# Two gated layers: GpSimd's residual sums by blocks after the second half's norm, and the next block's first products ahead of a block's second projection

## What was changed

The counters `ff_x_summed` and `ff_x_biased` count four blocks instead of one operation. GpSimd waits for `step(10)`, the last step of the second half's norm, instead of `heven(1)`, and then adds block by block. VectorE waits for the block's own `biased` count before each sum. On TensorE the twelve product steps are one loop, and the second projection of block b is issued after step 3b+3, the first of the next block; VectorE's multiplications and sums follow the same order. ScalarE loads the GELU's table before its last scaling of the norm instead of just before the first GELU.

```diff
--- before.py
+++ after.py
@@ -2455,8 +2455,8 @@
         self.YF = wk(10240, 2048).rearrange("p (s j f) -> p s j f", s=4, j=4)
         self.xt = ShiftedTranspose(k)
         self.kept = k.counter("x_kept_back", 16) if l else None
-        self.summed = k.counter("ff_x_summed", 1) if l else None
-        self.biased = k.counter("x_biased", 1)
+        self.summed = k.counter("ff_x_summed", 4) if l else None
+        self.biased = k.counter("ff_x_biased", 4)
         self.back = k.counter("ff_turned_back", 4)
         self.stats = k.counter("ff_stats", 32)
         self.step = k.counter("ff_steps", 10)
@@ -2492,12 +2492,13 @@
             m.then_inc(self.back.sem)
         self.pe_turn(e, 0)
         self.pe_turn(e, 1)
-        self.pe_block(e, 0)
-        self.pe_turn(e, 2)
-        self.pe_block(e, 1)
-        self.pe_turn(e, 3)
-        self.pe_block(e, 2)
-        self.pe_block(e, 3)
+        for n in range(12):
+            if n in (3, 6):
+                self.pe_turn(e, n // 3 + 1)
+            self.pe_hidden(e, n)
+            if n in (3, 6, 9):
+                self.pe_out(e, n // 3 - 1)
+        self.pe_out(e, 3)
 
     def pe_turn(self, e, b):
 
@@ -2509,21 +2510,24 @@
             m = e.transpose(PS[:, 6 + b % 2, j * 128:(j + 1) * 128], self.YF[:, b, j, :], k.eye)
         m.then_inc(self.turn.sem)
 
-    def pe_block(self, e, b):
+    def pe_hidden(self, e, n):
+
+        k, b, (off, w_) = self.k, n // 3, BLK3[n % 3]
+        s_ = slice(b * 512, (b + 1) * 512)
+        if n % 3 == 0:
+            e.wait_ge(*(self.hodd if b % 2 else self.heven)(b // 2 + 1))
+        elif n == 1:
+            e.wait_ge(*self.even(2))
+            e.wait_ge(*self.odd(2))
+        if n >= 2:
+            e.wait_ge(*self.gelu(n - 1))
+        e.matmul(k.bank(self.bank_of(2 * n), p1=w_), self.w1[:, HID2 + off:HID2 + off + w_], self.HN[:, s_], start=True, stop=True).then_inc(self.gate.sem)
+        if n >= 2:
+            e.wait_ge(*self.gated(n - 1))
+        e.matmul(k.bank(self.bank_of(2 * n + 1), p1=w_), self.w1[:, off:off + w_], self.HN[:, s_], start=True, stop=True).then_inc(self.value.sem)
+
+    def pe_out(self, e, b):
         k, PS = self.k, self.k.PS
-        s_ = slice(b * 512, (b + 1) * 512)
-        e.wait_ge(*(self.hodd if b % 2 else self.heven)(b // 2 + 1))
-        for kb, (off, w_) in enumerate(BLK3):
-            n = 3 * b + kb
-            if n == 1:
-                e.wait_ge(*self.even(2))
-                e.wait_ge(*self.odd(2))
-            if n >= 2:
-                e.wait_ge(*self.gelu(n - 1))
-            e.matmul(k.bank(self.bank_of(2 * n), p1=w_), self.w1[:, HID2 + off:HID2 + off + w_], self.HN[:, s_], start=True, stop=True).then_inc(self.gate.sem)
-            if n >= 2:
-                e.wait_ge(*self.gated(n - 1))
-            e.matmul(k.bank(self.bank_of(2 * n + 1), p1=w_), self.w1[:, off:off + w_], self.HN[:, s_], start=True, stop=True).then_inc(self.value.sem)
         e.wait_ge(*self.gated(3 * b + 3))
         if b >= 2:
             e.wait_ge(*(self.ln.added if self.ln else self.added)(b - 1))
@@ -2542,6 +2546,7 @@
         self.act_scale(e, 1)
         self.act_in(e, 0)
         self.act_logs(e, 1)
+        e.preload_act_table_set("gelu_and_others")
         self.act_scale(e, 3)
         for n in range(12):
             kb = n % 3
@@ -2600,28 +2605,35 @@
         self.dve_inverses(e, 1)
         self.dve_scale(e, 2)
         self.dve_in(e, 1)
-        for b in range(NB):
-            if b >= 2:
-                e.wait_ge(*self.out(b - 1))
-            for kb, (off, w_) in enumerate(BLK3):
-                n = 3 * b + kb
-                e.wait_ge(*self.value(n + 1))
-                e.wait_ge(*self.gelu(n + 1))
-                e.scalar_tensor_tensor(out=self.FH[b % 2][0:w_, kb, :], in0=k.bank(self.bank_of(2 * n + 1), p1=w_), scalar=c("fb1", l * 6 + kb, l * 6 + kb + 1, p1=w_), in1=self.GE[n % 3][0:w_, :], op0=ALU.add, op1=ALU.mult).then_inc(self.gated.sem)
-            if not b:
-                e.wait_ge(*self.biased(1))
-            if self.ln and b == 3:
-                self.ln.dve_first(e)
-                self.ln.dve_scale_first(e)
-            e.wait_ge(*self.out(b + 1))
-            pv = four(PS[:, b % 2, :])
-            if self.ln:
-                self.ln.dve(e, b, pv)
-            else:
-                xs = k.X[:, 4 * b:4 * b + 4, :]
-                e.tensor_tensor(xs, pv, xs, ALU.add).then_inc(self.added.sem)
-            if b == 1:
+        for n in range(12):
+            self.dve_gate(e, n)
+            if n in (3, 6, 9):
+                self.dve_sum(e, n // 3 - 1)
+            if n == 6:
                 self.dve_in(e, 3)
+        if self.ln:
+            self.ln.dve_first(e)
+            self.ln.dve_scale_first(e)
+        self.dve_sum(e, 3)
+
+    def dve_gate(self, e, n):
+        k, l, b, kb = self.k, self.l, n // 3, n % 3
+        w_ = BLK3[kb][1]
+        if b >= 2 and not kb:
+            e.wait_ge(*self.out(b - 1))
+        e.wait_ge(*self.value(n + 1))
+        e.wait_ge(*self.gelu(n + 1))
+        e.scalar_tensor_tensor(out=self.FH[b % 2][0:w_, kb, :], in0=k.bank(self.bank_of(2 * n + 1), p1=w_), scalar=k.c("fb1", l * 6 + kb, l * 6 + kb + 1, p1=w_), in1=self.GE[n % 3][0:w_, :], op0=ALU.add, op1=ALU.mult).then_inc(self.gated.sem)
+
+    def dve_sum(self, e, b):
+        k = self.k
+        pv, xs = four(k.PS[:, b % 2, :]), k.X[:, 4 * b:4 * b + 4, :]
+        e.wait_ge(*self.biased(b + 1))
+        e.wait_ge(*self.out(b + 1))
+        if self.ln:
+            self.ln.dve(e, b, pv)
+        else:
+            e.tensor_tensor(xs, pv, xs, ALU.add).then_inc(self.added.sem)
 
     def dve_stats(self, e, b):
 
@@ -2664,13 +2676,16 @@
             self.const.pool(e)
             e.wait_ge(*self.const.onpool(6))
         e.wait_ge(*self.xt.done(4))
-        e.wait_ge(*self.heven(1))
-        if self.l:
-            e.wait_ge(*self.kept(16))
-            e.tensor_tensor(k.X[:, :, :], k.X[:, :, :], self.X5.rearrange("p (t f) -> p t f", t=NT), ALU.add).then_inc(self.summed.sem)
-            e.wait_ge(*self.summed(1))
-        row = k.c("fb2", self.l * 128, (self.l + 1) * 128)
-        e.tensor_tensor(k.X[:, :, :], k.X[:, :, :], row.unsqueeze(1).broadcast_to([P, NT, P]), ALU.add).then_inc(self.biased.sem)
+        e.wait_ge(*self.step(10))
+        row = k.c("fb2", self.l * 128, (self.l + 1) * 128).unsqueeze(1).broadcast_to([P, 4, P])
+        for b in range(NB):
+            xs = k.X[:, 4 * b:4 * b + 4, :]
+            if self.l:
+                if not b:
+                    e.wait_ge(*self.kept(16))
+                e.tensor_tensor(xs, xs, self.X5[:, b * 512:(b + 1) * 512].rearrange("p (t f) -> p t f", t=4), ALU.add).then_inc(self.summed.sem)
+                e.wait_ge(*self.summed(b + 1))
+            e.tensor_tensor(xs, xs, row, ALU.add).then_inc(self.biased.sem)
         if self.tables:
             for n in range(LocalTables.STEPS):
                 self.tables.pool(e, 1, n)
```

## What the kernel has to compute

```python
def _layer(x, wqkv, qs, ksc, wo, lg, lb, w1, b1, w2, b2):
    ...
    x = x + o @ wo
    h = shift_token(x)
    mu = h.mean(-1, keepdims=True)
    var = h.var(-1, keepdims=True)
    h = (h - mu) / jnp.sqrt(var + 1e-05) * lg + lb
    h = h @ w1 + b1
    a, g = jnp.split(h, 2, axis=-1)
    h = a * jax.nn.gelu(g, approximate=False)
    x = x + h @ w2 + b2
    return x
```

## Where the time went without the edit

| | before |
|---|---|
| median of 3 runs | 2578.47 us (2573.18 to 2580.49) |
| the profiled execution, its own time | 2579.75 us |
| span of the trace | 2578.0 us |
| busy: TensorE, VectorE, ScalarE, GpSimd | 2385.0, 2009.2, 1485.4, 1202.6 us |
| granted TensorE clock, 937 to 954 us (first gated layer, norm and block 0) | 0.70 |
| granted TensorE clock, 954 to 984 us (its blocks) | 1.00 |
| granted TensorE clock, 1184 to 1206 us (second gated layer, norm and block 0) | 0.62 |
| granted TensorE clock, 1206 to 1240 us (its blocks) | 0.97 |
| the two passes of a gate product (L2523), block 1 of either layer | 1.02 us |
| ScalarE's table load before the first GELU, either layer | 1.28 us |

### Its profile

How to read it: one execution, slowest core, us unless ns; L and a number is a source line. 1 busy time by engine, 2 the same in 40 slices (tenths; PEclk the granted TensorE clock), 3 DMA queues, 4 the chain that set the end, 5 groups by cost and what they waited for, 6 DMA issues and landing times.

```text
span 2578.0 us, 41400 instructions
## 1 busy us (share of the span) xinstructions
PE 2385.0 (93%) x15006; PEld 1114.8 (43%) x15006; DVE 2009.2 (78%) x3088; ACT 1485.4 (58%) x2648; POOL 1202.6 (47%) x985
## 2 busy tenths in 40 slices
PE   6799997998969977997899999999999999999898
PEld 4444445452346754774333334333343334333345
DVE  7798886428979947875688897989888897989742
ACT  5586664637559946983555554555545554555462
POOL 2211112305847733762256665666656665666730
PEclk9799998999989999998999999999999999999999
DMA  5000001010000000000100000000000000000000
GB/s 218 1 1 1 1 1 59 1 70 1 0 17 2 2 1 1 2 2 17 46 5 10 10 6 9 10 10 6 9 9 10 10 6 9 10 10 9 6 1 17
DMA packets 21431, 39.37 MB, mean 15 GB/s; under 512 B 10542, under 2 KB 12718, under 8 KB 20332
## 3 DMA queue, kind: packets, MB, share of 16 engines
q1 hardware_dynamic: 21228, 36.73, 4.1%
HBM read 32.80 MB, written 2.35 MB: 14 GB/s over the span
## 4 chain that ended last, share of the span: by engine, by line
PE 76%; DVE 14%; ACT 4%; issue 4%; POOL 1%; DMA 0%; DVEq 0%; ACTq 0%; POOLq 0%; SPq 0%
PE PS L2978 16%; PE PS L2969 16%; PE PS L1393 6%; PE PS L2941 5%; PE PS L2151 2%; PE PS L2200 2%; PE PS L1375 2%; PE PS L814 2%; PE PS L815 2%; PE PS L816 2%; DVE NR L3189 1%; PE PS L2220 1%; PE PS L2924 1%; DVE WK L1925 1%; PE PS L2216 1%
## 5 line engine op out<-in xcount | busy, mean ns | idle before, releaser
L3088 ACT ACTIVATE WK<-PS 128x1024 f32<-128x1024 f32 x512 | 497.2, 1022 | 457.5 <-PE PS L2969 454.5
L3268 POOL TENSOR_TENSOR W<-W,WK 128x512 f32<-128x512 f32 x448 | 574.9, 1284 | 387.0 <-DVE W L3207 387.0
L3189 DVE TENSOR_REDUCE NR<-PS 128x2 f32<-128x1024 f32 x512 | 625.0, 1223 | 133.9 <-PE PS L2942 117.3
L2978 PE MATMUL PS<-WK,W 128*64 128x512 f32 x2048 | 494.1, 603 | 0.0
L2969 PE MATMUL PS<-WK 64*128 64x512 f16 (+1 forms) x4096 | 484.0, 376 | 0.6 <-issue 0.6
L3207 DVE TENSOR_TENSOR W<-W,WK 128x512 f32<-128x512 f32 x448 | 338.9, 759 | 9.1 <-ACT WK L3088 9.1
L2969 PEld LDWEIGHTS PS<-WK 64*128 64x128 f16 (+1 forms) x4096 | 199.0, 94 | 220.0 <-ACT WK L3088 6.5
L2978 PEld LDWEIGHTS PS<-WK,W 128*64 128x64 f32 x2048 | 124.0, 136 | 247.5 <-issue 170.0
L2941 PE MATMUL PS<-WK 64*128 64x512 f16 x512 | 195.4, 382 | 4.0 <-DVE NR L3189 3.5
L2942 PE MATMUL PS<-WK 64*128 64x512 f16 x512 | 195.4, 382 | 0.0
L2439 POOL TENSOR_TENSOR WK<-WK 128x768 f32<-128x768 f32 (+1 forms) x64 | 147.4, 2322 | 101.8 <-DVE WK L2364 101.8
(11 more groups left out here) (379 smaller groups left out, 4365.4 us busy)
## 6 DMA issues: line engine op xcount, KB each, us to landing
XB<-l_rdens SPq DMA_DIRECT2D x62, 128.0 KB, 2.9
W<-in_mw SPq DMA_DIRECT2D x8, 512.0 KB, 12.0
W<-in_l2w SPq DMA_DIRECT2D x1, 3114.0 KB, 11.6
W<-in_f1w SPq DMA_DIRECT2D x1, 2816.0 KB, 19.1
W<-in_l3w SPq DMA_DIRECT2D x1, 2816.0 KB, 9.9
W<-in_f3w SPq DMA_DIRECT2D x1, 2816.0 KB, 9.8
W<-in_mw SPq DMA_DIRECT2D x8, 256.0 KB, 12.4
W<-W SPq DMA_DIRECT2D x4, 384.0 KB, 3.7
```

Source lines behind the costliest of these rows:

```text
L2978: m = e.matmul(k.PS[64 * i:64 * i + 64, 4, :], self.V[:, kt, g, :], self.PTB[kt // 2 % 2][:, kt % 2, i, :], start=kt == 0, stop=kt == NT - 1)
L3088: e.activation(self.PTB[kt // 2 % 2][:, kt % 2, :, :], self.k.PS[:, 2 * (kt % 2):2 * (kt % 2) + 2, :], ACT.Exp, scale=1.0 / 64).then_inc(s ...
L3189: e.tensor_reduce(self.PM[ji % 2][:, u // 4, :, u % 4], self.k.PS[:, bk:bk + 2, :], AX.X, ALU.max).then_inc(self.maxes.sem)
L3268: e.tensor_tensor(ac, ac, p, ALU.add).then_inc(self.acc1.sem)
```

## Timing with the edit

Change in run time: -0.8%.

The changed kernel takes 2558.10 us (median of 5 runs, 2556.59 to 2563.68), the kernel before 2580.34 us (5 runs, 2573.18 to 2584.79). The ratio is 0.992, 95% interval 0.9901 to 0.9939: 22.2 us less. The profiled executions have spans of 2555.2 and 2578.0 us.

What follows compares the result with a forecast made beforehand. TensorE paces most of the kernel, but at the gated layers' starts VectorE's norm stalls behind GpSimd. Terms 5.4 + 7.8 + 3.1 + 5.0 = 21.3 us; 2578.5 - 21.3 = 2557.2, predicted 2557 us, between 2551 and 2564.

Steps and rivals of the forecast that it cites:

- The stall: Second half's norm in both gated layers: VectorE's small steps no longer wait behind GpSimd's 2048-column operations; 5.4 and 7.8 us.
- The clock: TensorE's products behind the norm's gap: clock back sooner once the gap closes; 1.6 us first layer, 1.5 (0 to 3.3) second.
- The order: Block b+1's first products fill the second projection's 0.84 us wait for the gate, three times per layer; 5.0 us.
- The table load: Earlier load of the GELU's table frees ScalarE of 1.28 us that TensorE hardly waited for; 0 us.
- The rival: GpSimd's eight shorter sums hold up VectorE in both layers, clock stays low through block 0; 2587 us, chance of slower 0.01.

## Afterwards

### Why the prediction was right

The forecast was 2557 us (2551 to 2564), faster; measured were 2558.1. Of its four terms, two were close and two were too small. That the time came out within 1 us of the forecast is partly luck: in the traces the terms add up to 2.9 us more than forecast.

- The stall: the forecast said that small steps of VectorE's norm stand still behind GpSimd's operations over 2048 columns, and that starting GpSimd behind the last step gives 5.4 and 7.8 us. This is the main cause of the outcome. The products that wait for the norm start 5.1 and 7.6 us sooner relative to the norm's first step, and the steps went from 4.32, 4.38 and 4.35 us to 0.17. With the start of GpSimd moved alone (one line), the two layers lose 18.4 of the 24.2 us that the full change takes from them, and the kernel took 2561.1 us against 2578.7. The mechanism is a wait for the running operation: with GpSimd early but in pieces of 512 columns, the steps took 1.09 to 1.19 us in the first layer, in pace with pieces of 1.23 us. The Trainium skill, page "SBUF — State Buffer", section "Who interferes with whom", says that a VectorE instruction with two inputs in SBUF contends with a GpSimd instruction that reads SBUF. The same page of the Trainium skill, section "Summary: rules for kernel authors", says that the second of the two to issue is blocked until the first finishes. The traces agree: 4.3 us beside a GpSimd operation of 4.5, 1.1 to 1.2 beside 1.23, and 0.65 beside 0.68.
- The clock: the forecast gave 1.6 and 1.5 us (0 to 3.3 in the second layer) for a clock that comes back sooner once TensorE's gap is closed. This term was mis-sized in the second layer: block 0's products took 3.67 and 3.60 us instead of 5.40 and 6.69, so 1.7 and 3.1 us, with the granted clock at 1.00 instead of 0.68 and 0.55. Extra products put into the gap of the old kernel, with the stall left in, gave 3.87 us in both layers, so the clock does account for it. The forecast took 1.5 us, near the middle of its range, for the second layer, whose products ahead of the gap already ran slow (2.07 and 1.88 us a pair instead of 1.02). After the change the level came back by the first product behind the norm, a pair of 1.02 us, so nearly the whole range was gained.
- The order: the forecast counted only the 0.84 us wait ahead of each of three second projections per layer, 5.0 us. This term was mis-sized too: the stretch behind block 0's products shrank by 3.32 us in each layer, 6.6 us in all, 1.11 per block (8.27 us from one projection to the next, 1195.17 - 1186.90, instead of 9.38). Issued right behind a product, a projection's row is also 0.10 us shorter (2.84 instead of 2.94) and starts 0.16 us before the row of the product ahead ends (1194.31 + 1.02 - 1195.17; ends are modelled), so 0.84 + 0.10 + 0.16 = 1.10 us per block. With GpSimd's part put back and the new order kept, the stretch was the same to a hundredth of a microsecond (28.15 and 28.41).
- The table load: the forecast put the earlier load at 0. With the load put back in its old place, one run, block 0's products ended 0.27 us sooner in the first layer and 0.40 us later in the second, where TensorE was still at the low level, so 0 is right within some tenths.
- The rival, that GpSimd's shorter sums now hold up VectorE's scaling, input and gates, fell. Beside GpSimd's operations these took 1.36, 0.80 and 0.75 us in the changed kernel, as in the second layer of the kernel before, where GpSimd was idle by then (1.36, 0.80 and 0.75). They read PSUM and at most one tensor in SBUF. The Trainium skill, page "SBUF — State Buffer", section "Who interferes with whom", says that a VectorE instruction with at most one SBUF input, outside its two-port modes, does not contend with GpSimd, and the trace agrees for these three. The sums themselves were not in the way either, and not because of the blocks: with GpSimd started late but its operations left whole, they ended at 1198.29 us, and VectorE's first sum came at 1198.38, right behind its projection (1198.27).

Terms forecast: 13.2 + 3.1 + 5.0 + 0 = 21.3 us. Terms in the trace: 12.7 + 4.8 + 6.6 + 0 = 24.2 us. Medians: 22.2 us. The spans of the two traces differ by 22.8 us and not by 24.2, as the profiled run of the changed kernel was 1.0 us later before the first layer's norm and 0.4 us slower in unedited stages. What is left between terms, spans and medians (up to 2.0 us) is smaller than the 7 us by which the runs of the changed kernel differ.

### What to carry to other kernels

Look for small VectorE instructions whose time is far above that of their twins. Here a step over 8 columns took 4.3 us, with the same line at 0.17 us elsewhere; it ended within 0.05 us of a GpSimd instruction, and such a step can cost as much as that instruction lasts. Moving GpSimd's slack work behind the last small step of a chain (one line here) is worth more than cutting it into pieces: with pieces of a quarter seven of the eight steps still took 1.1 to 1.2 us. When TensorE waits in such a gap, price the slow products behind it as well, and when a stage alternates long products with a projection that waits for the last of them, issue the next block's first products in between.

### What the runs showed of the hardware that was not expected

- How long the low clock lasts behind the gap does not follow from the gap's length. Before, TensorE idled 5.60 and 7.42 us, and block 0's products took 5.40 and 6.69 us. With GpSimd's part put back and the new order kept, the gaps were nearly the same, 5.18 and 7.39 us, and the products took 5.83 and 5.14. With GpSimd started early but in pieces the gaps were shorter, 3.65 and 1.95 us, and the products took 6.55 us in the first layer, at a clock of 0.56, and 3.67 in the second, at 1.00. Each is one trace.
- GpSimd's four pieces of 512 columns without a wait between them take 4.94 us, one operation over 2048 columns 4.50: splitting costs it a tenth.
- GpSimd itself was not slowed by the steps that waited for it: its four pieces took 4.93 us with four VectorE steps queued behind them and 4.94 us with none.
